# Transformer tower, second layer: the 192 input features of queries, keys and values split 128 + 64 in place of 96 + 96

## Chip, cores and metric

The kernel runs on one core of one Trainium2 chip. The metric is the device time of one execution in microseconds (us); lower is better. All data is float32, the matmuls too, and the profile shows each float32 matmul as two records of TensorE (MATMUL) and two weight loads (LDWEIGHTS).

## What is computed

Images of 112 x 112 become 49 patches and a class token, so 32 sequences of 50 tokens with 192 features. The first layer is a gated recurrence and a mixture of eight experts (the best two of each token). The second layer is complex attention and a switch layer. The change is in the projections of this attention:

```python
h = h + _L1_attn_ref(_layernorm(h), Wqr, Wqi, Wkr, Wki, Wv)

# x = layernorm(h): 32 x 50 tokens, D = 192 features, H = 12 heads of 16
qr = _heads(x @ Wqr.T); qi = _heads(x @ Wqi.T)      # real and imaginary queries
kr = _heads(x @ Wkr.T); ki = _heads(x @ Wki.T)      # and keys
v  = _heads(x @ Wv.T)
sr = (qr kr + qi ki) / 4 ; si = (qi kr - qr ki) / 4
probs = softmax(sqrt(sr * sr + si * si))
ctx = probs @ v
```

## The kernel before, in words

The second layer begins at line 859 of TensorE's program, some 290 us into the span, when the experts are done. It works on CHUNKS = 4 chunks of CB = 8 sequences. A sequence takes 64 rows of a tile (50 tokens and padding), so a chunk is four tiles of 128 rows (TILES), or 400 real columns once it is turned (CT = 8 x 50).

For one chunk, the way from h to attention is this. VectorE adds the experts' outputs to h and takes the statistics (add_experts, L1692), GpSimd makes the reciprocal deviation (L581, L583), VectorE applies it (normed, L1705, which calls norm_apply, L1391) and writes x_tok. TensorE turns x_tok (turn, L642, instructions L647) in two groups of 96 features, eight transposes, ScalarE copies each group into xT (turned, L1081, L1085), with 96 partitions in use. Then come three blocks on TensorE:

- queries_keys (L870, matmuls L881). The 384 columns of query weights (12 heads x 32, real and imaginary) and the 384 of key weights go in HG = 3 groups j of 128. In each j there are four matmuls of 96 rows, 128 weight columns and 400 moving columns: query with feature group 0, query with group 1, key with group 0, key with group 1. Query and key have a PSUM bank each. ScalarE copies the queries out (queries, L1197, L1203), VectorE the keys (keys, L1711, L1717).
- values (L885, matmuls L893). For each of eight sequences s_, for the even and the odd heads (`odd`), two matmuls over the two feature groups: 96 rows, 64 weight columns (the sequence's rows of xT are the weights) and 96 moving columns. Even heads go to PSUM partitions 0 to 63, odd heads to 64 to 127 of one bank. There are 32 matmuls and 64 records in a chunk.
- mapped_keys (L899, L907). Three matmuls of 128 rows and 400 columns.

The order of the work on TensorE is written by hand, L1007 to L1069. Chunk 0 runs all three blocks before the loop. Inside the loop, iteration c holds the scores of chunk c (L922), the transposes for chunk c+1 (L1039), some of the query and key groups of chunk c+1 (L1043, EARLY: j = 0 and 1 in iteration 0, j = 0 alone in iterations 1 and 2), the switch layer's outputs of chunk c-1 (L1002, and the 8-row bias matmul L1003), the attention of chunk c (transposes L946, context L957), and after it the other query and key groups, the values and the mapped keys of chunk c+1. ScalarE's order in an iteration is squares and roots of the scores, the copy of x, GELU of the switch layer (L1279), queries, exponentials (L1243), and copies of the turned weights (L1251). VectorE's is sums of squares and shifts, add_experts(c+2), early keys (L1717), output(c-1) (L1831), normed(c+2) (L1395), then the turned weights (L1763) and the context. So normed(2) and normed(3) stand ahead of the turned weights of iterations 0 and 1.

SyncE issues the late_loads (weights of the second layer, L493) after the first layer's last patches. The expert loop has the same kind of split in it already: L822 are matmuls of 128 rows, 128 weight columns and 128 moving columns, and L833 those of 64 rows, alternately in rows 0 to 63 and 64 to 127.

Of the kernel before, what the change touches and what calls it, by code (L numbers as in the profile page):

```python
# [18 lines left out]
ALU = mybir.AluOpType  # L19
# [45 lines left out]
def build(nc, A, out):  # L65
    with ExitStack() as ctx:
# [137 lines left out]
        behind = sb("behind", [P, TABLE, E - 1])  # L204

        here[0] = shared
        wq = sb("wq", [FG, 2, HG * P])
        wk = sb("wk", [FG, 2, HG * P])
        wv = sb("wv", [FG, 2, D])
        enc_w = sb("enc_w", [FG, 2, R1])  # L210
        enc_b = sb("enc_b", [R1, 1])
        sw_w = sb("sw_w", [R1 + 1, E])
# [23 lines left out]

        sc = sb("sc", [P, TILES * HEADS, HALF])
        kk = sb("kk", [P, HG, CB, 2, T])
        y_first = two("y_first", [P, TILES, D])  # L240
        y_second = two("y_second", [P, TILES, D])
# [33 lines left out]
            for name in ("stats_done", "var_done", "eps_added", "rstd_done", "x_done", "xT_in_psum", "xT_done"))  # L275
        exps_done = sem("exps_done")
        gate_step = sem("gate_step")
        route_step = sem("route_step")
        second_done = sem("second_done")
        chosen_done = sem("chosen_done")  # L280
# [143 lines left out]
        def spread(ap, n):  # L424
# [8 lines left out]
            (g_w[FG:FG + 1, 1, :], A["Gb"]), (gate_w[:, :, :], A["Wg"]),  # L433
        ]
        late_loads = [
            (wq[:, :, :], A["Wq"]), (wk[:, :, :], A["Wk"]), (wv[:, :, :], A["Wv"]),
            (enc_w[:, :, :], A["enc_w"]), (enc_b[:, :], A["enc_b"]), (sw_w[:, :], A["sw"]),
            (s_w1[0:FG, :, :], A["s_w1"]), (s_w2[:, :, :], A["s_w2"]), (s_b2[FG:FG + E, :], A["s_b2"]),
        ]
# [16 lines left out]
        with nc.Block() as block:  # L456
# [184 lines left out]
            def _(pe):  # L641
# [225 lines left out]
                FFN = [(6, 7, 5, 4)] * (CHUNKS - 1) + [(0, 1, 2, 3)]  # L867
                EARLY = [range(2)] + [range(1)] * (CHUNKS - 1)

                def queries_keys(c, groups):  # L870

                    for j in groups:
                        if j == 1 and c:
                            pe.wait_ge(out_ready, c - 1)
                        if j == 2 and c:
                            pe.wait_ge(ctx_scaled, TILES * c)
                        for bank, w, there in ((2 + 2 * j, wq, q_in_psum), (3 + 2 * j, wk, k_in_psum)):
                            for g in range(2):
                                if j == 0 and w is wq:
                                    group_there(2, c + 1, g)  # L880
                                mm = pe.matmul(ps[:, bank, 0:CT], w[:, g, P * j:P * j + P], seqs(xT[0][0:FG, g, :]),  # L881
                                               start=(g == 0), stop=(g == 1))
                            mm.then_inc(there, 1)

                def values(c):  # L885

                    if c:
                        pe.wait_ge(pT_act_done, TILES * c - 1)
                        pe.wait_ge(pT_dve_done, TILES * c - 1)
                    for s_ in range(CB):  # L890
                        for odd in range(2):
                            for g in range(2):
                                mm = pe.matmul(ps[HALF * odd:HALF * odd + HALF, s_ // 4,  # L893
                                                  FG * (s_ % 4):FG * (s_ % 4) + FG],
                                               xT[0][0:FG, g, HALF * s_:HALF * s_ + HALF],
                                               wv[:, g, FG * odd:FG * odd + FG], start=(g == 0), stop=(g == 1))
                    mm.then_inc(v_in_psum, 1)

                def mapped_keys(c):  # L899
# [104 lines left out]
                                       start=False, stop=True)  # L1004
                    mm.then_inc(s_out_in_psum, 1)

                turn(2, 0, 0, 1)  # L1007
                queries_keys(0, range(HG))
                values(0)
                mapped_keys(0)  # L1010
                for c in range(CHUNKS):
                    later_ffn = c > 0
                    more = c + 1 < CHUNKS
                    if later_ffn:
                        pe.wait_ge(q_done, 3 * c + 3)
                        pe.wait_ge(k_done, 3 * c + 3)
                        turn(3, 1, FFN[c - 1][0], c)
                    scores(c, 0)
                    if later_ffn:
                        encode(c - 1)  # L1020
                    scores(c, 1)
                    if later_ffn:
                        switch_logits(c - 1)
                        hidden(c - 1, 0, range(3))
                    if not later_ffn:
                        keep_awake(5, 8)
                    scores(c, 2)
                    if later_ffn:
                        turned_choice(c - 1)
                    scores(c, 3)  # L1030
                    if not later_ffn:
                        keep_awake(5, 8)
                    if later_ffn:
                        pe.wait_ge(onehotT_done, c)
                        hidden(c - 1, 0, [3])
                        hidden(c - 1, 1, range(2))
                    if more:
                        pe.wait_ge(squares_done, TILES * c + TILES)
                        turn(2, 0, 0, c + 2)  # L1039
                    if later_ffn:  # L1040
                        hidden(c - 1, 1, range(2, 4))
                    if more:
                        queries_keys(c + 1, EARLY[c])  # L1043
                    else:
                        pe.wait_ge(squares_done, TILES * c + TILES)
                        keep_awake(0, 12)
                    if later_ffn:
                        outputs(c - 1, 0)
                        if more:
                            outputs(c - 1, 1)  # L1050
                    attention(c)
                    if more:
                        queries_keys(c + 1, range(EARLY[c].stop, HG))
                        values(c + 1)
                        mapped_keys(c + 1)
                    else:
                        outputs(c - 1, 1)
# [14 lines left out]
            def _(act):  # L1072
# [121 lines left out]
                EARLY = [range(2)] + [range(1)] * (CHUNKS - 1)  # L1194
                FFN = [(6, 7, 5, 4)] * (CHUNKS - 1) + [(0, 1, 2, 3)]

                def queries(c, groups):  # L1197

                    for j in groups:
# [79 lines left out]
                        nc.scalar.activation(seqs(s_hidT[:, m, :]), packed(ps[:, FFN[c][m], 0:CT]),  # L1279
                                             ACT.Gelu).then_inc(s_hid_done, 1)  # L1280

                turned(2, 0, 0, 1)
                queries(0, range(HG))
                low_values(0)
                mapped_keys(0)
                for c in range(CHUNKS):
# [13 lines left out]
                    square(c, 3)  # L1300
                    root(c, 2)
                    if more:
                        turned(2, 0, 0, c + 2)
                    root(c, 3)
                    if c:
                        gelu(c - 1)
# [21 lines left out]
            def _(dve):  # L1328
# [344 lines left out]
                nc.vector.memset(xeT[0:R1, :], 0.0)  # L1673
                nc.vector.memset(xeT[R1:R1 + 1, :], 1.0)
                nc.vector.memset(sc[:, :, T:HALF], 0.0)
                dve.wait_ge(xsT_done, MOE_TILES + 2)
                dve.wait_ge(w1_act_done, MOE_TILES + 2)
                dve.wait_ge(w1_dve_done, MOE_TILES + 2)
# [26 lines left out]
                def normed(c):  # L1705

                    if c:
                        dve.wait_ge(xT_in_psum[2], 2 * c)
                    norm_apply(2, 0, lambda i: h_tile(c, i), c + 1)

                def keys(c, groups):  # L1711

# [171 lines left out]
def _layout(x, cls_tok, L0_tok_W, L0_attn_V_w, L0_attn_U_w, L0_attn_E1_w, L0_attn_E1_b, L0_attn_E2_w, L0_attn_E2_b,  # L1884
# [37 lines left out]
    def complex_heads(re, im):  # L1922

        both = np.stack([np.asarray(re).reshape(HEADS, DH, D), np.asarray(im).reshape(HEADS, DH, D)], 1)
        return groups(both.reshape(HEADS * 2 * DH, D).T)

    np_["Wq"] = complex_heads(L1_attn_Wqr, L1_attn_Wqi)
    np_["Wk"] = complex_heads(L1_attn_Wkr, L1_attn_Wki)

    order = [(n % HG) * 4 + n // HG for n in range(HEADS)]  # L1930
    wv = np.asarray(L1_attn_Wv).reshape(HEADS, DH, D)[order[0::2] + order[1::2]]
    np_["Wv"] = groups(wv.reshape(D, D).T)
    np_["enc_w"] = groups(L1_ffn_enc_w)
    np_["enc_b"] = np.asarray(L1_ffn_enc_b).reshape(R1, 1)
    np_["sw"] = np.concatenate([np.asarray(L1_ffn_sw_w), np.asarray(L1_ffn_sw_b)[None]], 0)
# [23 lines left out]
```

## Time and profile before

| | |
|---|---|
| median of 3 runs | 505.02 us (502.17 to 506.37) |
| the profiled execution's own time | 498.99 us |
| its span, first to last instruction | 497.2 us |
| TensorE matmuls busy | 448.1 us, 90% of the span |
| VectorE, ScalarE, GpSimd busy | 57%, 40%, 19% |
| mean granted TensorE clock | 0.966 of full |
| all L881 (queries and keys) | 48 + 48 records over four chunks |
| all L893 (values) | 256 records over four chunks |

How to read the profile: its page names the busy time of each engine, of 40 equal slices of the span, and of groups of instructions. The chain of waits goes back from the last instruction to what released each, so it tells what sets the end. The timeline has instructions in order of time, with neighbours of one line merged; there the first number is the start. The durations of merged matmul rows hold the modelled end of the last one, so the distance from one row's start to the next is the better measure of a pace.

### The profile page before, as it was taken

To read this page: it belongs to the slowest core of one execution; us is meant where nothing else is said; L and a number is where in the kernel's file an instruction comes from. 1 tells how busy PE (TensorE), PEld (TensorE's weight loads), DVE (VectorE), ACT (ScalarE), POOL (GpSimd) and SP (SyncE) were. 2 spreads that over 40 slices of the span, in tenths; PEclk is the share of its full clock that TensorE was granted. 3 is DMA by queue.
4 is the path that set the end of the run, shared out by engine and by line. 5 is a ranking of instruction groups with operands and counts; after the bars stand their busy time and mean duration, and the time that the engine had idled before them with its cause. 6 is when DMAs were issued, how large, how long until landed. Compare 5 with 4: busy or idle time off the path is not lost.

```text
span 497.2 us, 11860 instructions
## 1 busy us (share of the span) xinstructions
PE 448.1 (90%) x4000; PEld 377.3 (76%) x4001; DVE 281.7 (57%) x987; ACT 200.7 (40%) x433; POOL 93.0 (19%) x129
## 2 busy tenths in 40 slices
PE   4899999997599999999999849788998999999886
PEld 4689988887589999999999845556667667766744
DVE  7358767786534554545444556497576472754711
ACT  1243332352133543535434401661781386168140
POOL 1112444446512213122121121000000000000000
PEclk9998998899699999999999979999999999999999
DMA  8899300501311212112121163000000000000000
GB/s 307 286 401 398 112 28 26 152 27 39 110 38 48 56 30 66 38 43 63 37 59 40 46 171 96 1 2 3 1 1 27 1 3 0 26 3 1 2 25 26
DMA packets 29578, 35.30 MB, mean 71 GB/s; under 512 B 9258, under 2 KB 24874, under 8 KB 29542
## 3 DMA queue, kind: packets, MB, share of 16 engines
q1 hardware_dynamic: 24850, 28.45, 18.1%
q0 software_dynamic: 3072, 4.95, 3.0%
q10 hardware_dynamic: 1620, 1.42, 0.9%
q8 instruction: 23, 0.38, 0.3%
q14 instruction: 13, 0.11, 0.1%
HBM read 27.04 MB, written 9.14 MB: 73 GB/s over the span
## 4 chain that ended last, share of the span: by engine, by line
PE 71%; ACT 7%; DVE 7%; issue 5%; DMA 4%; POOL 3%; ACTq 1%; SPq 0%; POOLq 0%; DVEq 0%
PE ps L854 13%; PE ps L822 9%; PE ps L669 6%; PE ps L881 5%; PE ps L833 5%; PE ps L1002 4%; PE ps L990 3%; PE ps L893 2%; PE ps L922 2%; POOL xs_dram L599 2%; DMA gate_w<-in_Wg 2%; PE ps L907 2%; PE ps L957 2%; PE ps L713 2%; PE ps L1003 1%
## 5 line engine op out<-in xcount | busy, mean ns | idle before, releaser
L854 PE MATMUL ps<-w,hidT 128*128 x384 | 65.1, 326 | 0.0
L854 PEld LDWEIGHTS ps<-w,hidT 128*128 128x128 f32 x384 | 62.0, 190 | 0.0
L625 POOL DMA_INDIRECT ys_dram<-ys,y_place_now x32 | 31.2, 974 | 118.9 <-DVE ys L1664 113.9
L822 PE MATMUL ps<-xsT,low_now 128*128 128x128 f32 x384 | 50.6, 281 | 1.0 <-ACT xsT L1162 0.5
L822 PEld LDWEIGHTS ps<-xsT,low_now 128*128 128x128 f32 x384 | 45.5, 191 | 6.0 <-issue 3.4
L1186 ACT ACTIVATE hidT<-ps,b_act_now 128x128 f32<-128x128 f32 x96 | 28.2, 364 | 52.7 <-issue 50.1
L669 PE MATMUL ps<-w_tok,patches 128*128 128x192 f32 x192 | 43.6, 392 | 6.5 <-DMA w_tok<-in_w_tok 6.5
L581 POOL TENSOR_TENSOR rstd<-meanvar,eps 128x2 f32<-128x2 f32 (+1 forms) x24 | 5.1, 212 | 222.8 <-DVE meanvar L1789 104.5
L669 PEld LDWEIGHTS ps<-w_tok,patches 128*128 128x128 f32 x192 | 40.3, 233 | 6.8 <-DMA w_tok<-in_w_tok 6.2
L658 PE MATMUL ps<-ident 128*128 128x128 f32 x196 | 30.5, 318 | 13.5 <-DMA y_first<-ys_dram 8.3
L1649 DVE TENSOR_SCALAR hidT<-ps,b_dve_now 128x128 f32<-128x128 f32 x96 | 27.7, 344 | 23.3 <-PE ps L833 20.4
L658 PEld LDWEIGHTS ps<-ident 128*128 128x128 f32 x196 | 28.7, 230 | 14.5 <-issue 13.9
L599 POOL DMA_INDIRECT xs_dram<-x_tok,rows x32 | 32.2, 1007 | 30.2 <-DVE rows L1543 22.9
L1169 ACT COPY low_now<-w_low 128x768 f32 x34 | 28.3, 833 | 0.0
L1002 PE MATMUL ps<-s_w,s_hidT 128*128 128x192 f32 x128 | 25.1, 339 | 1.7 <-ACT s_hidT L1279 1.7
L833 PE MATMUL ps<-xsT,high_now 64*128 64x128 f32 x384 | 25.7, 280 | 0.0
L990 PE MATMUL ps<-xT,s_w 96*128 96x400 f32 (+1 forms) x64 | 24.2, 512 | 1.6 <-ACT xT L1271 1.6
L1002 PEld LDWEIGHTS ps<-s_w,s_hidT 128*128 128x128 f32 x128 | 20.4, 189 | 6.3 <-ACT s_hidT L1279 3.8
L833 PEld LDWEIGHTS ps<-xsT,high_now 64*128 64x128 f32 x384 | 22.7, 187 | 1.9
L1639 DVE COPY b_dve_now<-b 128x3 f32 x32 | 5.4, 169 | 30.2 <-issue 15.2
L1664 DVE TENSOR_TENSOR ys<-ps,b 128x192 f32<-128x192 f32 x32 | 11.4, 358 | 18.0 <-PE ps L854 9.6
L1744 DVE TENSOR_TENSOR sc<-squares 128x600 f32<-128x600 f32 x16 | 12.5, 782 | 15.5 <-ACT squares L1230 15.2
(217 smaller groups left out, 806.7 us busy)
## 6 DMA issues: line engine op xcount, KB each, us to landing
patches<-in_patches SPq DMA_DIRECT2D x7, 768.0 KB, 8.7
w<-in_W SPq DMA_DIRECT2D x8, 576.0 KB
xs<-xs_dram SPq DMA_DIRECT2D x36, 96.0 KB
w_low<-in_W_low SPq DMA_DIRECT2D x8, 384.0 KB
w_high<-in_W_high SPq DMA_DIRECT2D x8, 192.0 KB
y_first<-ys_dram SPq DMA_DIRECT2D x4, 384.0 KB, 3.7
y_second<-ys_dram SPq DMA_DIRECT2D x4, 384.0 KB, 4.4
out<-out_tok SPq DMA_DIRECT2D x8, 150.0 KB
```

Of the source, the lines that this page charges most:

```text
L599: nc.gpsimd.indirect_dma_start(out=xs_dram[:, :], out_offset=bass.IndirectOffsetOnAxis(ap=rows[:, k, 2 * c + i:2 * c + i + 1], axis=0), in ...
L625: nc.gpsimd.indirect_dma_start(out=ys_dram[:, :], out_offset=bass.IndirectOffsetOnAxis(ap=y_place_now[v][:, 0:1], axis=0), in_=ys[v][:, :] ...
L658: pe.matmul(ps[:, bank, 0:P], ident[:, :], ident[:, :], start=True, stop=True)
L669: mm = pe.matmul(ps[:, c % 2, D * i:D * i + D], pair_of(patches, c)[:, i, k, :], w_tok[:, k, :], start=(k == 0), stop=(k == KC - 1))
L822: mm = pe.matmul(ps[:, 4 + 2 * v + m // 3, P * (m % 3):P * (m % 3) + P], low_now[v][:, P * m:P * m + P], xsT[v][:, 0, :], start=(starts an ...
L833: mm = pe.matmul(ps[:, 4 + 2 * v + half, P * j:P * j + P], high_now[v][rows_, P * j:P * j + P], xsT[v][rows_, 1, :], start=(starts and j = ...
L854: mm = pe.matmul(ps[:, 2 * v + 1, 0:D], hidT[v][:, m, :], w2[:, bass.ds(experts[v], 1), D * m:D * m + D].rearrange("p e n -> p (e n)"), st ...
L990: mm = pe.matmul(ps[:, FFN[c][m], 0:CT], s_w1[0:k, g, P * m:P * m + P], seqs(xT[1][0:k, g, :]), start=(g == 0), stop=(g == 1))
L1002: pe.matmul(dst, s_hidT[:, m, P * i:P * i + P], s_w2[:, m, :], start=(m == 0), stop=False)
L1169: nc.scalar.copy(low_now[v][:, :], w1_low[:, bass.ds(e, 1), :].rearrange("p e n -> p (e n)")).then_inc(w1_act_done, 1)
L1186: last = nc.scalar.activation(hidT[v][:, m, :], ps[:, 4 + 2 * v, P * m:P * m + P], ACT.Relu, bias=b1_act_now[v][:, m:m + 1])
L1649: last = nc.vector.tensor_scalar(hidT[v][:, 3 + m, :], ps[:, 5 + 2 * v, P * m:P * m + P], b1_dve_now[v][:, m:m + 1], 0.0, ALU.add, ALU.max)
```

## The change

Features are split 128 + 64. x is written into x_wide, 256 columns to a row, and one further VectorE copy (all four tiles, 64 columns each) doubles features 128 to 191 behind it, so that the second group of transposes yields the 64 high features twice: in rows 0 to 63 and in rows 64 to 127 of x_split. On ScalarE, split_turned takes the place of turned(2, ...) and copies 128 partitions in place of 96, with the same 400 columns. Query and key of a group j take two matmuls of 128 rows and then one of 64 rows each, the query's in the lower rows and the key's in the upper ones. The values do the same for even and odd heads, for each sequence; both 64-row matmuls there write one PSUM bank, in different partitions. There are 12 query and key matmuls in a chunk as before, now six of 128 rows and six of 64, and 32 of the values, now 16 of 128 rows and 16 of 64. The weights are laid out anew: four loads in place of three, of the same bytes in all.

```diff
-        wq = sb("wq", [FG, 2, HG * P])
-        wk = sb("wk", [FG, 2, HG * P])
-        wv = sb("wv", [FG, 2, D])
+        qk_low = sb("qk_low", [P, 2, HG * P])
+        qk_high = sb("qk_high", [P, HG * P])
+        v_low_w = sb("v_low_w", [P, D])
+        v_high_w = sb("v_high_w", [P, FG])
+        x_wide = sb("x_wide", [P, TILES, D + HALF])
+        x_split = sb("x_split", [P, 2, CW])
...
+                def turn_split(c):
+                    pe.wait_ge(x_done[2], c + 1)
+                    for g in range(2):
+                        for i in range(TILES):
+                            mm = pe.transpose(ps[:, g, P * i:P * i + P], x_wide[:, i, P * g:P * g + P], ident[:, :])
+                        mm.then_inc(xT_in_psum[2], 1)
...
-                        for bank, w, there in ((2 + 2 * j, wq, q_in_psum), (3 + 2 * j, wk, k_in_psum)):
-                            for g in range(2):
-                                if j == 0 and w is wq:
-                                    group_there(2, c + 1, g)
-                                mm = pe.matmul(ps[:, bank, 0:CT], w[:, g, P * j:P * j + P], seqs(xT[0][0:FG, g, :]),
-                                               start=(g == 0), stop=(g == 1))
-                            mm.then_inc(there, 1)
+                        if j == 0:
+                            group_there(2, c + 1, 0)
+                        for n in range(2):
+                            pe.matmul(ps[:, 2 + 2 * j + n, 0:CT], qk_low[:, n, P * j:P * j + P], seqs(x_split[:, 0, :]),
+                                      start=True, stop=False)
+                        if j == 0:
+                            group_there(2, c + 1, 1)
+                        for n, there in ((0, q_in_psum), (1, k_in_psum)):
+                            rows_ = slice(HALF * n, HALF * n + HALF)
+                            pe.matmul(ps[:, 2 + 2 * j + n, 0:CT], qk_high[rows_, P * j:P * j + P], seqs(x_split[rows_, 1, :]),
+                                      start=False, stop=True).then_inc(there, 1)
...
                     for s_ in range(CB):
+                        at = slice(HALF * s_, HALF * s_ + HALF)
                         for odd in range(2):
-                            for g in range(2):
-                                mm = pe.matmul(ps[HALF * odd:HALF * odd + HALF, s_ // 4,
-                                                  FG * (s_ % 4):FG * (s_ % 4) + FG],
-                                               xT[0][0:FG, g, HALF * s_:HALF * s_ + HALF],
-                                               wv[:, g, FG * odd:FG * odd + FG], start=(g == 0), stop=(g == 1))
+                            pe.matmul(ps[HALF * odd:HALF * odd + HALF, s_ // 4, FG * (s_ % 4):FG * (s_ % 4) + FG],
+                                      x_split[:, 0, at], v_low_w[:, FG * odd:FG * odd + FG], start=True, stop=False)
+                        for odd in range(2):
+                            rows_ = slice(HALF * odd, HALF * odd + HALF)
+                            mm = pe.matmul(ps[rows_, s_ // 4, FG * (s_ % 4):FG * (s_ % 4) + FG],
+                                           x_split[rows_, 1, at], v_high_w[rows_, :], start=False, stop=True)
...
+                def split_turned(c):
+                    for g in range(2):
+                        act.wait_ge(xT_in_psum[2], 2 * c + 1 + g)
+                        if c:
+                            act.wait_ge(v_in_psum, c)
+                        nc.scalar.copy(seqs(x_split[:, g, :]), seqs(ps[:, g, :])).then_inc(xT_done[2], 1)
...
+                nc.vector.memset(x_split[:, :, :].rearrange("p g (s t) -> p (g s) t", t=HALF)[:, :, T:HALF], 0.0)
...
-                    norm_apply(2, 0, lambda i: h_tile(c, i), c + 1)
+                    dve.wait_ge(rstd_done[2], c + 1)
+                    for i in range(TILES):
+                        last = nc.vector.tensor_scalar(x_wide[:, i, 0:D], h_tile(c, i), meanvar[0][:, i, 0:1],
+                                                       rstd[0][:, i:i + 1], ALU.subtract, ALU.mult)
+                    last.then_inc(x_step, 1)
+                    dve.wait_ge(x_step, c + 1)
+                    nc.vector.tensor_copy(x_wide[:, :, D:], x_wide[:, :, P:D]).then_inc(x_done[2], 1)
```

## Rows read from the trace of the kernel before

**Rows 1.** The page, its 40 slices: the granted clock of TensorE in tenths

```profile
PEclk9998998899699999999999979999999999999999
```

**Rows 2.** The chain of waits, second layer: start us, length us, what

```profile
298.98 0.96 DVE x_tok L1395 x3
...
301.32 8.33 PE ps L881 x24
309.65 2.84 PE ps L893 x64
...
326.57 4.31 PE ps L881 x12
330.90 0.49 ACT q L1203
...
342.54 2.95 PE ps L881 x8
...
366.97 1.30 ACT s_hidT L1279 x3
...
377.42 0.95 DVE x_tok L1395 x3
...
384.56 5.57 PE ps L881 x16
```

**Rows 3.** Timeline of TensorE, chunk 0: start us, us, engine, line, names, shapes, records

```profile
306.80 1.50 PE L881 MATMUL ps<-xT,wq 96*128 96x400 f32 x4
308.14 1.50 PE L881 MATMUL ps<-xT,wk 96*128 96x400 f32 x4
309.58 2.91 PE L893 MATMUL ps<-wv,xT 96*64 96x96 f32 x64
312.42 2.28 PE L907 MATMUL ps<-kk,to_kk 128*128 128x400 f32 x6
```

**Rows 4.** Timeline of TensorE, expert loop, full-height and 64-row matmuls

```profile
203.88 1.58 PE L822 MATMUL ps<-xsT,low_now 128*128 128x128 f32 x12
205.39 1.61 PE L833 MATMUL ps<-xsT,high_now 64*128 64x128 f32 x24
206.93 0.82 PE L822 MATMUL ps<-xsT,low_now 128*128 128x128 f32 x5
```

**Rows 5.** One line, L833, in windows from 205.30 to 205.45 and to 205.63

```profile
L833 PE MATMUL ps<-xsT,high_now x2: 373/373/373, 205.4 to 205.4; 64*128 64x128 f32 x2
...
L833 PE MATMUL ps<-xsT,high_now x4: 272/322/373, 205.4 to 205.6; 64*128 64x128 f32 x4
```

**Rows 6.** Timeline of TensorE, the switch layer's outputs with their 8-row matmul

```profile
369.81 0.59 PE L1003 MATMUL ps<-s_b,xT 8*128 8x192 f32 x2
370.32 1.57 PE L1002 MATMUL ps<-s_w,s_hidT 128*128 128x192 f32 x8
371.82 0.59 PE L1003 MATMUL ps<-s_b,xT 8*128 8x192 f32 x2
```

**Rows 7.** Timeline of TensorE, 64-column weights after and before 32-row matmuls

```profile
352.18 1.56 PE L966 MATMUL ps<-xT,enc_w 96*64 96x400 f32 x4
353.66 0.89 PE L922 MATMUL ps<-kk,q 32*64 32x100 f32 x48
```

**Rows 8.** Groups of instructions: VectorE copies within SBUF; busy us, mean ns

```profile
L1640 DVE COPY high_now<-w_high 128x384 f32 x32 | 11.5, 360 | 0.0
...
L1639 DVE COPY b_dve_now<-b 128x3 f32 x32 | 5.4, 169 | 30.2 <-issue 15.2 <-DVE hidT L1649 15.1
```

**Rows 9.** Timeline, iteration 0: turned weights on VectorE, then TensorE's context

```profile
335.36 1.01 DVE L1763 COPY probsT<-ps 128x384 f32<-128x384 f32 x2
...
336.06 0.89 PE L957 MATMUL ps<-vals,probsT 128*64 128x34 f32 x24 [1.06 <-ACT probsT L1251]
```

**Rows 10.** The waits of SyncE's queue: total us, times, longest

```profile
SPq L452 <- DVE next_row_int L1584: 31.5, 1, 31.5
```

**Rows 11.** Timeline of VectorE ahead of the second layer

```profile
289.48 0.43 DVE L1682 MEMSET s_hidT<- 128x448 f32 x1 [1.28 <-DMA ys_dram<-ys,y_place_now]
```

More of the change, by code:

```diff
@@ L277, in build @@
         gate_step = sem("gate_step")
+        x_step = sem("x_step")
         route_step = sem("route_step")
@@ L435, in build @@
         late_loads = [
-            (wq[:, :, :], A["Wq"]), (wk[:, :, :], A["Wk"]), (wv[:, :, :], A["Wv"]),
+            (qk_low[:, :, :], A["qk_low"]), (qk_high[:, :], A["qk_high"]),
+            (v_low_w[:, :], A["v_low"]), (v_high_w[:, :], A["v_high"]),
             (enc_w[:, :, :], A["enc_w"]), (enc_b[:, :], A["enc_b"]), (sw_w[:, :], A["sw"]),
@@ L1005, in outputs @@
                     mm.then_inc(s_out_in_psum, 1)
-                turn(2, 0, 0, 1)
+                turn_split(0)
                 queries_keys(0, range(HG))
@@ L1038, in _ @@
                         pe.wait_ge(squares_done, TILES * c + TILES)
-                        turn(2, 0, 0, c + 2)
+                        turn_split(c + 1)
                     if later_ffn:
@@ L1280, in gelu @@
                                              ACT.Gelu).then_inc(s_hid_done, 1)
-                turned(2, 0, 0, 1)
+                split_turned(0)
                 queries(0, range(HG))
@@ L1302, in _ @@
                     if more:
-                        turned(2, 0, 0, c + 2)
+                        split_turned(c + 1)
                     root(c, 3)
@@ L1924, in complex_heads @@
         both = np.stack([np.asarray(re).reshape(HEADS, DH, D), np.asarray(im).reshape(HEADS, DH, D)], 1)
-        return groups(both.reshape(HEADS * 2 * DH, D).T)
-    np_["Wq"] = complex_heads(L1_attn_Wqr, L1_attn_Wqi)
-    np_["Wk"] = complex_heads(L1_attn_Wkr, L1_attn_Wki)
+        return both.reshape(HEADS * 2 * DH, D).T
+    wq = complex_heads(L1_attn_Wqr, L1_attn_Wqi)
+    wk = complex_heads(L1_attn_Wkr, L1_attn_Wki)
+    np_["qk_low"] = np.stack([wq[0:P], wk[0:P]], 1)
+    np_["qk_high"] = np.concatenate([wq[P:D], wk[P:D]], 0)
     order = [(n % HG) * 4 + n // HG for n in range(HEADS)]
     wv = np.asarray(L1_attn_Wv).reshape(HEADS, DH, D)[order[0::2] + order[1::2]]
-    np_["Wv"] = groups(wv.reshape(D, D).T)
+    wv = wv.reshape(D, D).T
+    np_["v_low"] = wv[0:P]
+    np_["v_high"] = np.concatenate([wv[P:D, 0:FG], wv[P:D, FG:D]], 0)
     np_["enc_w"] = groups(L1_ffn_enc_w)
```

## The prediction, made before the changed kernel ran

> **What bounds the kernel now.** I read the page's slices first, then the chain of waits over the second layer, then TensorE's timeline at the blocks that change. The granted clock is to be seen in the last 16 of 40 slices, from 298 us on: nine tenths or more [rows 1], so in the second layer every pace below is one at the 2.4 GHz level. The chain [rows 2] tells where a saving or a loss would count. The queries and keys of chunk 0 stand in it whole (24 records, 8.33 us), those of chunk 1 twice (12 records up to ScalarE's copy of a query at 330.90, then 8 for j = 2), and of chunk 2, with j = 1 and 2, as 16 records (5.57 us); chunk 3 repeats chunk 2. The value matmuls stand in it in all four chunks, 64 records and 2.84 us each. Missing is the early j = 0 of chunks 2 and 3: there TensorE waits for ScalarE's GELU (s_hidT at 366.97), so whatever these matmuls win or lose is hidden. VectorE's x_tok stands in the chain twice, before chunk 0 and at 377.42 in iteration 1, where it delays the turned weights.
>
> **The pace of a record.** In chunk 0 one wq row begins at 306.80 and the next, wk, at 308.14: 1.34 us for four records of 400 columns, 0.335 each, or 0.84 ns per column [rows 3]. So a record of 128 columns takes 0.107, one of 192 columns 0.161, one of 96 columns 0.080. The values take 312.42 - 309.58 = 2.84 us for 64 records [rows 3]; one after the other they would take 64 x 0.080 = 5.1. So the even and the odd heads, whose weights lie in different halves of the array's columns, already run side by side: 32 slots of 0.080 = 2.6 us, and some 0.25 around them. This decides most of what follows: the values have little to gain from lower and upper rows. After the change, for a sequence, the two low matmuls make two slots and the two high ones two more, which is four slots as now.
>
> **Do 64-row matmuls really run in pairs?** The expert loop shows it: 12 of them (24 records) take 206.93 - 205.39 = 1.54 us, 6 full-height ones (12 records) take 205.39 - 203.88 = 1.51 [rows 4], and 24 x 0.107 would be 2.6. The first records begin as a pair, with the second pair 0.2 later [rows 5]. So a query and a key of 64 rows take the time of one: two slots of 0.335.
>
> **Part 1, values.** Slots: 32 before, 32 after, 0. Transitions: a sequence goes to 64 rows and back, 16 in a chunk, one of which (out of the block, into L907) is there already; 15 are new, 15 x 0.14 = 2.1 us. Nothing lies beside it: TensorE is in the chain at all four places. 4 x 2.1 = **+8.4 us** (0 to +14).
>
> **Part 2, queries and keys.** In each j eight record slots become six, -0.67 us, and each j has one transition in and one out. In chunk 0: 24 slots become 18, -2.01; six transitions, of which the last (into the 64-column values) exists already, +5 x 0.20; together -1.0. In chunks 2 and 3, j = 1 and 2 are in the chain: -4 x 0.335 + 3 x 0.20 = -0.74 each, -1.5. In chunk 1, j = 2: -0.67 + 0.20 = -0.5. The early j = 0, 1 of chunk 1 are a loss, since what counts there is the second query, on which ScalarE waits [rows 2]. Before, it is ready after 12 slots (4 + 4, then 4 of its own); now also after 12 (6, then 4 low and 2 high), but with three transitions, +0.6. It runs beside the delay of part 3 on VectorE: the context waits for both engines' turned weights, VectorE's first from 335.36 and TensorE following at 336.06 [rows 9]. I take +0.5 for the two together (0.34 to 0.6). Sum of part 2: -1.0 - 1.5 - 0.5 + 0.5 = **-2.5 us**. If transitions were free it would be -2.01 - 1.34 - 1.34 - 0.67 + 0.34 = -5.0; at 0.24 each it is about -2.1.
>
> **Part 3, the copy of the high features.** 128 x 256 elements within SBUF. Copies of 384 and of 3 elements take 0.360 and 0.169 [rows 8]; in between, by elements, 0.30, and 0.04 for the semaphore between it and the applying instruction: 0.34 (0.17 to 0.40). Before chunk 0 and in iteration 1 VectorE's x is in the chain [rows 2], so twice: **+0.7 us**. In iteration 0 it is counted in part 2; for chunk 1's x, VectorE has time while TensorE is at chunk 0's queries.
>
> **Edits at nothing.** The transposes move 128 columns as before; their weights are 128 columns in place of 96, loaded beside a 0.107 us stream. ScalarE's copies have the same 400 columns. The new wait for v_in_psum is long met. The tenth late load is issued ahead of a 31.5 us wait in SyncE's queue [rows 10]; if that cover were gone it would be one issue. The memset of x_split's padding (224 elements, by the 448-element row some 0.2 us) lies ahead of a place where VectorE is idle for 1.28 us [rows 11].
>
> **Sum.** 8.4 - 2.5 + 0.7 = +6.6 us. On the profiled execution's own 499.0 us (span 497.2) that is 505.6; the three runs have their median 6 us higher, at 505.0, so I forecast 505.0 + 6.6 = **511.6 us**, slower by 1.3%.
>
> **Rivals.**
> A. The transitions don't cost what the rows say: the weights of the next height are loaded while the other streams, or rows may change freely while the weight columns stay 64. With free transitions in the values alone it is 511.6 - 8.4 = 503.2; with all free the sum is 0 - 5.0 + 0.7 = -4.3, 500.7 us. For it: no row has 128 to 64 rows at 64 columns. Against: 32-row to 96-row at 64 columns costs 0.14 [rows 7], and both other pairs of rows agree. This is the way to "not slower", and it decides where the price of a transition falls under some 0.4 of mine: the transitions in the sum are 8.4 + 2.4 + 0.2, of which 6.6 is net.
> B. The two high value matmuls of a sequence can't run side by side, because they write one PSUM bank. The pairs of L833 and of the queries and keys write two banks each, so the paired rows [rows 4, 5] don't cover this case; the even and odd values of now share a bank, but not different rows. Price: two more slots of 0.080 for a sequence, 32 x 0.16 = 5.1 us: 516.7.
> The Trainium skill speaks for B: "TensorEngine Tiling (Array Packing)", Gotcha 1: PSUM Pressure, has it that different row tiles cannot access the same PSUM bank at the same time. No row here tests it, since every row-tiled pair in this trace goes to banks of its own.
> C. Pairs are staggered where they stand alone: the lower half's second record must begin before the upper half's first, so that a pair takes three slots and only a long run of pairs reaches two. Price: nine pairs of queries and keys in the chain x 0.335 = 3.0, and one slot for each of two pairs in 32 sequences, 64 x 0.080 = 5.1: 519.7. Against it: the first two records of L833 begin together [rows 5], which a stagger excludes, if these two are the two halves.
> The Trainium skill's page "TensorE: Matmul & The Clock Gate", Part 3, The mechanism, says that matmuls start and end strictly in program order, which by itself would give C; the first pair of the expert loop agrees with it only if the program doesn't place a half's two records next to each other.
> D. The copy of x is dearer or more of it is in the chain: at most 0.4 us in each chunk, 1 us more. It changes nothing in the sign.
>
> **Chances.** Forecast 0.62 (its own range 508.5 to 514.5, from transitions of 0.10 to 0.18 at 64 columns, 60 x 0.04 = 2.4 to either side, and half a microsecond for the rest), A 0.18, B 0.12, C 0.08. About 1% is what a measurement of this kernel can tell from no change, 500.0 to 510.1 us. A lies in "same" but for its lower end: 0.15 same, 0.03 faster, with 0.01 of scatter from the rest, 0.04. Of the forecast about a quarter, 0.15, falls under 510.1. So slower is 0.47 + 0.12 + 0.08 = 0.67, less 0.01 of scatter, 0.66; same is 0.30; faster 0.04. The range 503.0 to 517.5 takes in the forecast with both bounds of its main cost, the half of A in which the values alone are free, and B, and leaves out C and the rest of A.
>
> **What the profile after would show.** Right: the stretch of the value matmuls (first of them to the first L907 equivalent) goes from 2.84 to about 4.9 us in every chunk, with a weight load that is not overlapped at each change of height. Queries and keys of chunk 0 go from 8.3 to 7.3 us, j = 1 and 2 of chunk 3 from 5.6 to 4.8. A VectorE copy of about 0.3 us stands between x and the transposes. The granted clock stays at its upper level. Wrong: a value block of 2.9 us (A), of 6.2 us (B or C, and C also has queries and keys above 8 us in chunk 0), or a chain in which TensorE's value matmuls no longer stand.

## The result, and the profile after

The changed kernel takes 511.44 us (median of 10 runs, 506.02 to 526.85), the kernel before 502.29 beside it (10 runs, 497.43 to 506.37), 9.15 us less. The ratio is 1.0187, with a 95% interval of 1.0134 to 1.0240: slower. Two executions of the changed kernel are not among the ten, the profiled one (516.25 us) and one of 501.44.

The medians in this document take all executions, while a ratio can leave out those that are over 1.5% above their kernel's fastest (the slow ones, nine of the changed kernel's twelve and only one of e1's six), so that it need not be the quotient of the medians.

Not all of a run's time is the kernel's. The page of the changed kernel has the span and the granted clock (in tenths, 40 slices):

```profile
span 514.5 us, 11872 instructions
...
PEclk9799888897689999999999969888999999999999
```

The span is 17 us over the 497.2 of before, but the clock is lower too, in the first slices and again in slices 26 to 28, where it was nine tenths before [rows 1]. The stretches of the profile, changed kernel (columns: us; busy time of each engine; granted clock; DMA share; GB/s), show it at its beginning and at the start of the second layer:

```profile
0.00:145.00 145.00, 126.53 (x694) 115.03 (x696) 94.46 (x385) 40.80 (x91) 52.06 (x81) 0.86 0.47 163
...
307.60:352.60 45.00, 38.22 (x471) 25.54 (x470) 30.14 (x78) 20.19 (x31) 2.41 (x4) 0.92 0.07 19
```

and the kernel before had 0.91 and 1.00 there (from 145 to 285 us both have 1.00):

```profile
0.00:145.00 145.00, 126.12 (x741) 114.48 (x743) 95.25 (x388) 42.37 (x96) 52.11 (x81) 0.91 0.48 165
...
300.07:345.07 45.00, 37.52 (x478) 26.49 (x478) 31.40 (x84) 20.47 (x32) 3.62 (x6) 1.00 0.06 19
```

The first 145 us run the same program in both kernels, the changed kernel itself has 0.89 there in its second profile (e1), and so nothing ties the 0.86 to the change. Every run lists its mean clock, and over all runs a time falls by 4.3 us when the clock is 0.01 higher. With that slope, 18 runs of the changed kernel (the twelve above and six of e1; mean clock 0.951) and 86 of the kernel before (0.951) differ by 7.8 us at equal clock, give or take 0.9 (95%). To see the change itself I therefore read a second profile of the changed kernel (e1 below), which has 1.00 in the first 45 us of the second layer. Its timeline of TensorE in chunk 0, to set beside [rows 3] (first number the start):

```profile
303.84 1.61 PE L893 MATMUL ps<-x_split,qk_low 128*128 128x400 f32 x4 [0.20 <-ACT x_split L1222]
305.38 0.94 PE L899 MATMUL ps<-x_split,qk_high 64*128 64x400 f32 x4
306.25 1.61 PE L893 MATMUL ps<-x_split,qk_low 128*128 128x400 f32 x4
...
311.08 0.39 PE L910 MATMUL ps<-v_low_w,x_split 128*64 128x96 f32 x4
311.40 0.38 PE L914 MATMUL ps<-v_high_w,x_split 64*64 64x96 f32 x4
311.71 0.39 PE L910 MATMUL ps<-v_low_w,x_split 128*64 128x96 f32 x4
```

A slot is the time that one record streams when nothing runs beside it. A group j of queries and keys takes 306.25 - 303.84 = 2.41 us, of which the pair of 64 rows has 0.87 (two slots of 0.335 and one change of height). The pair stands alone here, and its first two records begin together, the other two follow 0.4 us later. The line's instructions in the windows from 305.30 to 305.60 and to 306.20:

```profile
L899 PE MATMUL ps<-x_split,qk_high x2: 600/600/600, 305.4 to 305.4; 64*128 64x400 f32 x2
...
L899 PE MATMUL ps<-x_split,qk_high x4: 495/548/600, 305.4 to 305.8; 64*128 64x400 f32 x4
```

A sequence of the values takes 311.71 - 311.08 = 0.63 us: 0.32 low, 0.31 high, and half of each phase isn't streaming (two slots of 0.080 are 0.16). The weight loads of the same stretch show what goes with it:

```profile
310.21 0.30 PEld L899 LDWEIGHTS ps<-x_split,qk_high 64*128 64x128 f32 x4 [0.57 <-issue]
311.08 0.20 PEld L910 LDWEIGHTS ps<-v_low_w,x_split 128*64 128x64 f32 x4 [0.57 <-issue]
311.39 0.19 PEld L914 LDWEIGHTS ps<-v_high_w,x_split 64*64 64x64 f32 x4
311.71 0.20 PEld L910 LDWEIGHTS ps<-v_low_w,x_split 128*64 128x64 f32 x4
```

The first load of each phase begins with the phase (311.08, 311.39, 311.71), not during the matmuls ahead of it, and at L899 and L910 the loader had sat idle for 0.57 us while a long matmul of the other height streamed. A change of the weight columns alone also keeps a load back: in the kernel before the values' first load, 96 rows as those ahead of it but 64 columns in place of 128, begins with the block too, and there it costs 309.58 - 308.14 - 1.34 = 0.10 us.

```profile
309.57 2.72 PEld L893 LDWEIGHTS ps<-wv,xT 96*64 96x64 f32 x64 [0.57 <-issue]
```

The chain of waits of e1, beside [rows 2], has all four value blocks and the later queries and keys. The early ones of chunk 1, 4.31 us at 326.57 there, are no longer in it; VectorE's work on chunk 2 stands in their place:

```profile
331.99 1.41 DVE h L1726 x4
...
337.89 1.26 DVE x_wide L1739 x4
...
346.55 1.61 PE ps L893 x4
348.16 0.87 PE ps L899 x4
349.03 0.32 PE ps L910 x4
...
354.06 2.21 PE ps L926 x6
...
390.61 1.54 PE ps L893 x4
392.15 0.87 PE ps L899 x4
```

From 349.03 to 354.06 are the 5.03 us that the values of a chunk now take. In iteration 0, beside [rows 9], the timeline of e1 is:

```profile
335.19 0.49 ACT L1230 COPY q<-ps 128x400 f32<-128x400 f32 x1 [1.92 <-PE ps L899]
...
339.17 0.29 DVE L1743 COPY x_wide<-x_wide 128x256 f32<-128x256 f32 x1
339.38 1.01 DVE L1797 COPY probsT<-ps 128x384 f32<-128x384 f32 x2
...
340.08 0.89 PE L976 MATMUL ps<-vals,probsT 128*64 128x34 f32 x24 [0.80 <-DVE probsT L1797]
```

From the first query matmul (330.26 there, 326.57 before) to this context block are 9.82 us, 9.49 before: 0.33 later. ScalarE's second query copy comes 335.19 - 330.26 = 4.93 us after that matmul, 4.33 before (330.90 in [rows 2]), so the query is 0.60 later; VectorE's turned weights start 339.38 - 330.26 = 9.12 us after it, 8.79 before. The context block follows VectorE's 0.33 and not the query's 0.60.

### The profile page after: what moved, and what is told of

Read it like the earlier page. It is cut to its first block, busy times and chain, and to the rows that moved or that the text cites. A ratio compares the mean times of both kernels' runs of the same rounds, so it can differ in the third digit from the quotient of the medians.

```text
span 514.5 us, 11872 instructions
## 1 busy us (share of the span) xinstructions
PE 464.0 (90%) x4000; PEld 382.3 (74%) x4001; DVE 282.9 (55%) x992; ACT 200.9 (39%) x433; POOL 92.9 (18%) x129
## 4 chain that ended last, share of the span: by engine, by line
PE 77%; ACT 6%; DVE 5%; DMA 4%; issue 4%; ACTq 1%; POOL 1%; DVEq 1%; SPq 0%; POOLq 0%
PE ps L859 11%; PE ps L827 9%; PE ps L674 6%; PE ps L663 5%; PE ps L838 4%; PE ps L1021 4%; PE ps L893 3%; PE ps L1009 3%; PE ps L941 2%; PE ps L718 2%; PE ps L910 2%; PE ps L914 2%; PE ps L899 2%; DMA gate_w<-in_Wg 2%; PE ps L965 2%
## 5 line engine op out<-in xcount | busy, mean ns | idle before, releaser
L663 PE MATMUL ps<-ident 128*128 128x128 f32 x196 | 36.3, 360 | 12.7 <-DMA y_first<-ys_dram 8.7
L663 PEld LDWEIGHTS ps<-ident 128*128 128x128 f32 x196 | 34.3, 269 | 14.0 <-issue 13.5
L1257 ACT ACTIVATE squares<-ps 128x1200 f32<-128x1200 f32 x16 | 18.7, 1170 | 7.4 <-PE ps L941 7.3
```

The source lines that it names most:

```text
L663: pe.matmul(ps[:, bank, 0:P], ident[:, :], ident[:, :], start=True, stop=True)
```

## The experiments

Rivals: A (the changes are free and the loss lies elsewhere), B (two row tiles can't write one PSUM bank at once), C (a lone pair is staggered), and K, added after the result (the change lowers the clock).

By "stretch" I mean the second layer from the first transpose of x to the end of the span; it leaves out the clock of the first 290 us. What came out:

```
label                            block of    stretch   clock, first   median    ratio to before      at equal clock,
                                 values, us  us        45 us of it    us        (95% interval)       us over before
before                           2.84        197.1     1.00           502.29
after                            5.03        206.9     0.92           511.44    1.0187 (1.013-1.024)
e1_after_again                   5.03        203.5     1.00           510.80    1.0224 (1.015-1.030)  +7.2
e2_values_full_height            2.79        196.9     0.94           498.90    0.9945 (0.990-0.999)  -4.1
e3_values_grouped                2.94        197.2     0.92           500.32    0.9993 (0.994-1.005)  -2.7
e4_queries_keys_full_height      5.03        207.3     0.96           508.61    1.0200 (1.014-1.026)  +9.7
e5_both_grouped                  2.94        196.6     0.90           500.77    0.9908 (0.984-0.997)  -4.2
e6_qk_grouped_values_full        2.79        194.6     0.92           498.08    1.0006 (0.997-1.005)  -3.6
e7_all_full_height               2.79        197.6     1.00           501.87    0.9983 (0.993-1.004)  +1.9
e8_no_copy                       5.03        205.4     0.96           513.06    1.0226 (1.014-1.031)  +7.1
e9_values_by_two                 3.83        200.3     0.96           501.90 (one run)
e10_both_grouped_again           2.94        196.6     0.90           499.96    0.9934 (0.990-0.997)  -3.6
e11_qk_grouped_values_full_again 2.79        194.7     0.96           498.03    0.9899 (0.983-0.997)  -5.0
e12_before_again                 2.84        198.9     0.97           508.03    1.0106 (1.003-1.018)  +0.8
```

The medians of the kernel before beside them are 500.46 us for e1 to e4, 502.74 for e5 to e8, 503.86 for e9 to e11 and 503.07 for e12. The last column takes each set of kernels that ran on one chip with the runs of the kernel before there, fits one slope of time against mean clock within them (-3.9 to -4.5 us for 0.01), and compares at a clock of 0.955; its 95% intervals are 1.1 to 1.9 us to either side. A stretch at a clock below 1.00 is longer by what that costs, 0.8 (e4) to 3.4 us (the first profile of the changed kernel against e1).

**e1, the changed kernel again.** No edit.

> The changed kernel once more, beside the next three on one chip. Theory T (every change of matmul height costs 0.14 to 0.20 us, all else as forecast): 6.6 us over the kernel before, ratio 1.013; with the measured 0.155 per change in the value block, 7.5 us, 1.015. Rival K (the change also lowers the granted clock at the start of the second layer, which costs 3 us more): ratio 1.019, and the granted clock between the first value block and the next query block is again below 0.95, where the kernel before had 1.00. If the low clock was chance, it is 1.00 there in this profile, or as often low in kernels without the change.

The stretch, at full clock in both profiles, is 203.5 us against 197.1: +6.4, and 7.60 us from the first adding of the experts' outputs to the first transpose against 7.26: +0.3 for the copy. Sum +6.7. K's condition, a clock below 0.95 in this place, isn't met here; yet the measured ratio is 1.022, as K has it. The stretch speaks for T. The medians are 10.3 us apart, 3.6 more than this profile shows, and the clocks account for that: at equal clock it is 7.2 us, give or take 1.4. The ratio compares executions with a mean clock of 0.954 to ones of 0.961, which is 3 us by the slope.

**e2, values at full height.** The high matmul reads all 128 rows; the weights are zero where the other half's rows are:

```diff
-                                           x_split[rows_, 1, at], v_high_w[rows_, :], start=False, stop=True)
+                                           x_split[:, 1, at], v_high_w[:, FG * odd:FG * odd + FG], start=False, stop=True)
```

> The high value matmuls take all 128 rows, with weights that are zero in the other half's rows: same 32 matmuls of 96 columns in a chunk, same result, no change of height inside the block. T: the value block falls from 5.0 us to 2.8 to 2.9 us in every chunk, 15 changes x 0.155 x 4 = 9.3 us less than the changed kernel, and so 1.8 to 2.5 us under the kernel before (ratio 0.995 to 0.997). Rival A (changes of height cost nothing at 64 columns, the 5.0 us come from something else in the new operands, as the copies of x or the layout): block stays near 5 us. Rival B (the two high matmuls can't share a PSUM bank at once): here both are in one row tile, so B gives a gain of 5 us at most, block 3.7 us.

The timeline at the values of chunk 2, TensorE's matmuls and then one of its weight loads:

```profile
390.97 0.39 PE L910 MATMUL ps<-v_low_w,x_split 128*64 128x96 f32 x4
391.19 0.34 PE L914 MATMUL ps<-v_high_w,x_split 128*64 128x96 f32 x4
391.35 0.34 PE L910 MATMUL ps<-v_low_w,x_split 128*64 128x96 f32 x4
...
391.10 0.23 PEld L914 LDWEIGHTS ps<-v_high_w,x_split 128*64 128x64 f32 x4
```

The same matmuls, with the same operands but for their height, come at 0.165 us a phase where they took 0.315. The weights of a phase are now loaded 0.09 us ahead of its matmuls (391.10 and 391.19), in e1 0.01 us ahead (311.39 and 311.40). The block is 2.79 us. A falls, and the price of a change is (5.03 - 2.79) / 15 = 0.149 us. Over the runs e2 is 4.1 us under the kernel before at equal clock, give or take 1.1, where I had 1.8 to 2.5.

**e3, values grouped.** All low matmuls first, then all high ones; only the first low one of a bank has start set:

```diff
+                    for s_ in range(CB):
...
+                                      start=(s_ % 4 == 0), stop=False, skip_group_check=True)
+                    for s_ in range(CB):
...
+                                           start=False, stop=(s_ % 4 == 3), skip_group_check=True)
```

> All 16 low value matmuls of a chunk first, then its 16 high ones: same work, 64-row pairs still write one PSUM bank, one new change of height for a chunk in place of 15. T: block 5.0 - 14 x 0.155 = 2.85 to 2.9 us, 8.7 us less than the changed kernel. B: the high half stays serial, 16 matmuls x 0.16 = 2.6 us beside 1.3 us for the low half, block 4.1 us. C (a lone pair takes three slots, a run of pairs two): as T here, so C and T are told apart by the changed kernel's own phases (0.315 us each).

```profile
394.38 1.54 PE L910 MATMUL ps<-v_low_w,x_split 128*64 128x96 f32 x32
395.85 1.54 PE L917 MATMUL ps<-v_high_w,x_split 64*64 64x96 f32 x32
397.32 0.94 PE L930 MATMUL ps<-kk,to_kk 128*128 128x400 f32 x2
```

The two halves take 1.47 us each. The upper one has its pairs in different rows and one bank, and is as fast as the lower one, so B falls. So does C, by the changed kernel's own lone pairs: 0.31 us a phase, where a third slot would make 0.39, and the first two records of L899 begin together.

**e4, queries and keys at full height.** The pairing of part 2 is undone in the same way, the values stay as changed.

```diff
-                            pe.matmul(ps[:, 2 + 2 * j + n, 0:CT], qk_high[rows_, P * j:P * j + P], seqs(x_split[rows_, 1, :]),
+                            pe.matmul(ps[:, 2 + 2 * j + n, 0:CT], qk_high[:, n, P * j:P * j + P], seqs(x_split[:, 1, :]),
                                       start=False, stop=True).then_inc(there, 1)
```

> Only the high query and key matmuls take all 128 rows with zeros in the other half's rows; the values stay as in the changed kernel. It undoes the pairing of part 2. T: a group j goes from 2.41 to 2.69 us (eight slots of 0.336), queries and keys of chunk 0 from 7.25 to 8.1 us, and the whole 2.0 to 2.5 us slower than the changed kernel. Rival: if pairs and their changes cancel more than forecast, the difference is under 1 us.

Chunk 0's queries and keys take 8.25 us against 7.24 in e1, j = 2 of chunk 1 2.88 against 2.41, and the later pair of groups 5.57 against 4.83 (twice): 3.0 us in the four places. My 2.0 to 2.5 was too low, because it took off the early groups' loss, which this edit doesn't give back. The stretch is 3.8 us longer; 0.8 of it lies where its clock is lower. The raw medians say the opposite (508.61 against 510.80), the clocks too (mean 0.962 against 0.951), and at equal clock it is 2.5 us slower than e1, give or take 1.9.

**e5 to e8.** Queries and keys grouped as well (e5); queries and keys grouped, values at full height (e6); all at full height (e7); the changed kernel without the copy, which leaves the high features out of the keys and the odd values (e8).

```diff
                     for j in groups:
...
                         for n in range(2):
                             pe.matmul(ps[:, 2 + 2 * j + n, 0:CT], qk_low[:, n, P * j:P * j + P], seqs(x_split[:, 0, :]),
                                       start=True, stop=False)
+                    for j in groups:
                         if j == 0:
                             group_there(2, c + 1, 1)
```

> Values grouped as before in this study, and queries and keys grouped too: in each call all 128-row matmuls of its groups j first, then the 64-row pairs. T, in the layer-two stretch (first transpose of x to the end of the span, 197.1 us in the kernel before, 203.5 in the changed one): values 4 x 2.1 less, queries and keys 4 changes of height less in chunk 0 (0.8), 2 less in chunks 2 and 3 (0.4 each): 193.5 us, so 3.6 us under the kernel before, ratio 0.993. Rival (grouping of queries and keys gains nothing, as the later copies of j = 0 take it back): 195.1 us, ratio 0.996.

> Queries and keys grouped, values with full-height zero-padded matmuls (2.79 us in a chunk, not 2.94). T: layer-two stretch 192.9 us, 4.2 us under the kernel before, ratio 0.992, the fastest so far.

> Both the high query and key and the high value matmuls at full height with zeros: the counts and slots of the kernel before, with the new layout, order of queries and keys, and the copy of x. What is left over the kernel before is the layout's own price. T: the copy 0.3 us at two places, and up to 0.7 us because the query of a group is ready after six slots in place of four: stretch 198.0 to 198.6 us, 0.9 to 1.5 over the kernel before, ratio 1.002 to 1.003. Rival (the new layout costs something that the forecast lacks): over 199.5 us.

> The changed kernel without the VectorE copy of the high features: the columns behind x are zero, so keys and odd values lack their high features; everything else as in the changed kernel. T: 0.3 us at each of two or three places, stretch 202.6 to 202.9 us against 203.5. Rival D (the copy is in the chain of every chunk, or costs more): 1.2 us less or more.

e5's queries and keys of chunk 0, on TensorE's timeline:

```profile
303.92 4.30 PE L893 MATMUL ps<-x_split,qk_low 128*128 128x400 f32 x12 [0.20 <-ACT x_split L1227]
308.14 2.29 PE L900 MATMUL ps<-x_split,qk_high 64*128 64x400 f32 x12
310.36 0.88 PE L911 MATMUL ps<-v_low_w,x_split 128*64 128x96 f32 x16
```

6.44 us against 7.24: the four changes that are gone were worth 0.20 each. In chunks 2 and 3 it is 4.42 against 4.83. The stretches of e5 and e6 came out 1.7 to 3.1 us over my figures, with clocks of 0.90 and 0.92 in their first 45 us. e7 has 1.00 there and is 0.5 us over before, where I had 0.9 to 1.5: the stretch missed its range downward. (With the 0.3 us ahead of the stretch, e7 has 0.8 us in all.) I had counted with a query that is ready later in iteration 0; from the first query matmul there to j = 2 are 16.29 us in e7 and in e1, 15.97 before, which is VectorE's delay and no more. e8 is at the first transpose 7.26 us after the first adding, as before the change, and from the transposes of iteration 1 to the next queries 21.41 us against e1's 21.74: 0.34 and 0.33 us for the copy at these two places. Its stretch missed my range upward (205.4 against 202.6 to 202.9), with j = 2 of chunk 1 at 4.05 us in place of 2.41 at a low clock.

**e9, values by two.** Two sequences low, then the same two high.

> Values in groups of two sequences: low four, high four, and so on, 8 phases in a chunk in place of 16 (changed kernel, 5.03 us) or 2 (grouped, 2.94 us). T (a fixed price for each change of height): 2.94 + 6 x 0.149 = 3.84 us for the block. Rival (the cost comes from something else that grouping all eight removed, such as how early weights are loaded across a whole half): not on this line, under 3.5 or over 4.2 us.

```profile
391.71 0.55 PE L911 MATMUL ps<-v_low_w,x_split 128*64 128x96 f32 x8
392.19 0.55 PE L918 MATMUL ps<-v_high_w,x_split 64*64 64x96 f32 x8
392.67 0.55 PE L911 MATMUL ps<-v_low_w,x_split 128*64 128x96 f32 x8
```

The block is 3.83 us. With 0, 1, 7 and 15 changes inside it, it is 2.79, 2.94, 3.83 and 5.03 us: a line of 0.149 us for one.

**e10 and e11, the two best again.**

> The version with everything grouped once more, beside the next one on one chip. T: the stretch of layer two is 3.3 us under the kernel before at full clock, ratio 0.990 to 0.995. If the first result was chance: ratio 1.00.

> Queries and keys grouped, values at full height, once more. T: 0.6 us under the version with everything grouped (2.79 in place of 2.94 us in four value blocks), so ratio 0.989 to 0.994. The first result (1.0006) against it: if the version really gains nothing, 0.998 to 1.003 again.

Both came out under the kernel before. e11's first result, 1.0006 (e6), and its second, 0.9899, hardly overlap in their intervals (0.9965 to 1.0047 and 0.9827 to 0.9971), though the kernel is the same. The first missed its forecast of 0.992; it compares executions with a mean clock of 0.953 to ones of 0.960, and the medians of that set are 498.08 and 502.74. At equal clock the two are -3.6 and -5.0 us.

**e12, the kernel before against itself.**

> The kernel before, unchanged, once more: a second profile of it and its times beside themselves. Rival K (the change or its layout lowers the granted clock in iteration 0 of the second layer, as in six of eleven profiles with the new layout, where the group j = 2 of chunk 1 took 4.05 us in place of 2.42): here this group takes 2.88 us again at a clock of 1.00. If the dip is chance, it may show here too (about 4.7 us), and the mean clock over all its runs is no higher than that of the changed kernel. Ratio 1.000.

Its ratio to itself is 1.0106, with an interval that leaves out 1, at a mean clock of 0.945 against 0.954. It rests on the four of its six executions that took 507 us and more: the other two, 500.13 and 502.31, are no slower than the kernel before beside them (median 503.07), and at equal clock nothing is left (+0.8, give or take 1.9). The timeline of TensorE at j = 2 of chunk 1:

```profile
341.97 2.80 PE L881 MATMUL ps<-xT,wq 96*128 96x400 f32 x4 [0.91 <-DVE ctx_tok L1773]
344.56 2.06 PE L881 MATMUL ps<-xT,wk 96*128 96x400 f32 x4
346.55 0.68 PE L893 MATMUL ps<-wv,xT 96*64 96x96 f32 x10
```

This group takes 4.58 us in place of 2.88, and from 336 to 347 us the granted clock is 0.84 (columns as in the stretches above):

```profile
336.00:347.00 11.00, 9.57 (x116) 6.55 (x114) 7.83 (x27) 1.45 (x3) 1.21 (x2) 0.84 0.01 1
```

So the low clock in iteration 0, after attention's short matmuls with idle time between them, comes in the kernel before too. K falls as a necessary effect of the change; the mean clocks over 18 and 86 runs, 0.951 each, don't show it as a likely one either. That the change makes the dip more frequent or deeper is not excluded: ten of the twelve profiles with the new split are below 1.00 in these 45 us, 0.945 in the mean, and the kernel before has only two (1.00 and 0.97).

## Why the prediction was right, point by point

The forecast was +6.6 us, 1.3%; the profile at full clock shows +6.7, the runs 7.8 at equal clock and 9.15 between the medians, in the stated range and on the side that was given the most chance. That the forecast time, 511.6 us, lies 0.2 us from the measured median of 511.44 is luck: it starts from 505.0, and ten runs of the kernel before have their median at 502.29, so the base was 2.7 us too high, while the difference between the medians came out 2.6 us above the forecast.

- **What bounds it.** TensorE's value blocks stayed in the chain in all four chunks, while the early queries of chunk 1 left it. And the early j = 0 of chunks 2 and 3 cost and gave nothing (3.02 us from its first matmul to the next block, 3.01 before).
- **No gain in the values.** Four slots a sequence before and after: with the changes of height gone, 2.79 us against 2.84 (e2).
- **Price of a change.** Taken at 0.14 and 0.20, measured 0.149 (e2, e3, e9) and 0.20 (e5). Part 1 is (5.03 - 2.84) x 4 = +8.8 us, forecast +8.4.
- **Queries and keys.** Chunk 0: 8.26 to 7.24 us, -1.0 as forecast. j = 2 of chunk 1: -0.47. Chunks 2 and 3: 5.57 to 4.83, -0.74 each. The early groups of chunk 1: +0.33, where I took +0.5 between 0.34 and 0.6. Here the path was in part wrong: the second query is 0.60 us later, as forecast, but the chain of e1 goes through VectorE there (h, x_wide, its copy, the turned weights), and the context is later by VectorE's 0.33 alone. In e7, where the query is later by 0.67, the delay is the same. The part is -2.6 us, forecast -2.5.
- **The copy.** 0.29 us long, 0.33 to 0.34 at each of its places, forecast 0.34.
- **What it missed.** The sign that the granted clock stays at its upper level failed in the first profile, through a thing that also happens in the kernel before. And the statement that about 1% can be told from no change was too bold as long as the clock is left out: e12's ratio is 1.1% off itself, by its executions with low clocks. What stays open is the 1 us between 6.7 in one profile and 7.8 over the runs at equal clock. It is no larger than what the equal-clock column is off elsewhere: the prices read from the traces give -2.2 us for e2 (-0.2 in the values, -3.0 in queries and keys, +1.0 for the copy at three places) and +0.8 for e7, and the column has -4.1 and +1.9.

The rule of the Trainium skill behind rival B ("TensorEngine Tiling (Array Packing)", Gotcha 1: PSUM Pressure), that different row tiles can't access one PSUM bank at once, doesn't show as a price here: 16 such matmuls of a chunk took 1.47 us, the same as 16 that don't differ in rows (e3). The two writes lie in different halves of the partitions; a pair in the same partitions wasn't tried. The first point under Key Properties on that page of the Trainium skill, that changing the tiling mode drains TensorE, agrees with the 0.149 us for each change in e2, e3 and e9 with 64 weight columns; the traces show the price and the late weight load, the draining itself they don't show. Rival C, for which the prediction names "TensorE: Matmul & The Clock Gate" of the Trainium skill, falls by the first two records of L899, which begin together at 305.4 us; in which order the program places the records of a pair, the rows don't tell.

## What to carry to other kernels

Matmuls of half height save only what they stream: a pair of two 400-column matmuls saved 0.67 us and cost 0.40 for going there and back, a pair of 96 columns, which already ran side by side, saved nothing and cost 0.30. So count the changes of height against the slots saved, and put all matmuls of one height together: the same arithmetic, grouped, went from 5.03 to 2.94 us a chunk. Where pairing the short ones saves no streaming, as in the values, zero-padding them to full height is as good or better (2.79 us); where it does, as in the queries and keys of chunk 0, grouping is better (6.44 us against 8.25 padded). And before a ratio near 1% is believed on a kernel whose clock varies from run to run, compare at equal granted clock, in a stretch of the profile, or let the old kernel run against itself.

## What the runs showed of the hardware that was not expected

The granted clock at the start of the second layer was 1.00 in three of fourteen profiles and 0.90 to 0.97 in the others, and it differs between two profiles of one kernel (0.92 and 1.00 for the changed one, 1.00 and 0.97 for the one before). A run differs by 4.3 us for each 0.01 of its mean clock, and this accounts for 88% of the variance between runs of one kernel. Three of the twelve ratios would be read wrongly without it (e4 beside e1, e6 beside e11, e12 against itself).

A change of height costs the same whether one pair of short matmuls stands between two changes, or two, or eight: the value block lies on one line of 0.149 us for each change with 1, 7 and 15 of them.
